# A gated delta-rule decoder layer on eight cores: a new order for its opening, its last turn, its drain and its feed-forward's end

**Profile.** The page is one execution under the profiler, slowest core; times in us unless marked ns, Lnnn a source line. Parts: engine busy times, 40 slices in busy tenths (PEclk is TensorE's granted clock), DMA queues, the critical chain, the costliest instruction groups (busy, mean ns, idle before and its releaser), DMA issues. The chain is left out here.

```text
span 310.3 us, 8561 instructions; the slowest of 8 cores (303.2 to 310.3 us)
## 1 busy us (share of the span) xinstructions
PE 278.1 (90%) x3112; PEld 225.6 (73%) x3112; DVE 228.6 (74%) x805; ACT 185.7 (60%) x519; POOL 174.4 (56%) x372
## 2 busy tenths in 40 slices
PE   7895887699999999999997999999998598998882
PEld 6685676488768777886895788778866497887761
DVE  0379678766997898889789968997898338524783
ACT  1441393846776675779578756966774418363533
POOL 7036771878297858776875978487857750000000
PEclk9798899959999999999999999999999959999999
DMA  6358004700354073308404430621001000000001
GB/s 151 111 109 224 13 1 115 229 2 0 89 186 162 3 216 107 113 12 265 159 4 111 165 108 0 210 90 47 2 0 55 16 4 3 0 0 2 0 2 34
DMA packets 20137, 24.20 MB, mean 78 GB/s; under 512 B 1696, under 2 KB 15680, under 8 KB 20096
## 3 DMA queue, kind: packets, MB, share of 16 engines
q1 hardware_dynamic: 19504, 23.47, 25.2%
q10 hardware_dynamic: 592, 0.20, 0.3%
HBM read 23.36 MB, written 0.29 MB: 76 GB/s over the span
## 5 line engine op out<-in xcount | busy, mean ns | idle before, releaser
L1045 DVE SCALAR_TENSOR_TENSOR conv<-bank,taps_w,conv 128x254 f32<-128x254 f32 (+2 forms) x192 | 76.8, 469 | 8.2 <-ACT conv L811 8.0
L469 PE MATMUL bank<-xT,w_in 128*128 128x256 f32 x256 | 66.0, 405 | 3.3 <-issue 1.6
L469 PEld LDWEIGHTS bank<-xT,w_in 128*128 128x128 f32 x256 | 49.2, 202 | 11.4 <-issue 4.5
L408 POOL TENSOR_TENSOR inv<-inv,prod 128x120 f32<-128x120 f32 (+14 forms) x120 | 46.1, 384 | 9.4
L384 POOL TENSOR_TENSOR own<-AT,half_of 32x256 f32<-32x256 f32 x32 | 28.7, 897 | 38.0 <-DVE AT L1090 29.4
L405 POOL TENSOR_TENSOR prod<-rowb,inv 128x120 f32<-128x120 f32 (+14 forms) x120 | 38.4, 320 | 16.8 <-DVE rowb L1108 0.2
L811 ACT ACTIVATE conv<-bank,taps_w 128x256 f32<-128x256 f32 x62 | 25.8, 467 | 19.1 <-PE bank L469 19.1
L654 PE MATMUL bank<-wo,xgT 128*128 128x256 f32 x128 | 30.2, 386 | 2.1 <-ACT xgT L879 2.1
L474 PE MATMUL bank<-w_in,xT 128*128 128x512 f32 x64 | 30.2, 594 | 0.0
L654 PEld LDWEIGHTS bank<-wo,xgT 128*128 128x128 f32 x128 | 23.5, 190 | 6.7 <-ACT xgT L879 3.8
L824 ACT ACTIVATE mixed<-conv 128x512 f32<-128x512 f32 x32 | 20.0, 626 | 9.0 <-DVE conv L1045 9.0
(11 more groups left out here) (201 smaller groups left out, 548.1 us busy)
## 6 DMA issues: line engine op xcount, KB each, us to landing
w_in<-L_attn_W_qkvz SPq DMA_DIRECT2D x16, 512.0 KB, 7.6
w_in<-L_attn_W_qkvz SPq DMA_DIRECT2D x16, 256.0 KB, 5.3
wo<-L_attn_W_out SPq DMA_DIRECT2D x8, 512.0 KB, 4.0
egb<-eg_scratch SPq DMA_DIRECT2D x14, 256.0 KB, 7.9
w2s<-L_ffn_w SPq DMA_DIRECT2D x1, 704.0 KB, 6.4
w1s<-L_ffn_w SPq DMA_DIRECT2D x1, 640.0 KB, 4.8
w3s<-L_ffn_w SPq DMA_DIRECT2D x1, 640.0 KB, 4.9
x_sb<-x SPq DMA_DIRECT2D x1, 256.0 KB, 3.1
```

Of the source, the lines that this page charges most:

```text
L408: pool.tensor_tensor(inv[:, :, r + 1:BASE], inv[:, :, r + 1:BASE], pr, ALU.subtract).then_inc(inv_step, 1)
L469: last = nc.tensor.matmul(bank[j % 2][:, i * TOK:(i + 1) * TOK], w_in[f.par][:, k, tile_of(j, i), :], xT[:, k, :], start=(k == 0), stop=(k ...
L1045: dve.scalar_tensor_tensor(out=z[:, seqs, s:T], in0=y[:, seqs, 0:T - s], scalar=taps_w[:, TAPS - 1 - s, ch:ch + 1], in1=z[:, seqs, s:T], o ...
```

**Starting point.**

| what | before |
|---|---|
| time, median of 3 runs | 311.46 us (308.73 to 311.55) |
| the profiled execution's own time | 312.01 us |
| span of its slowest core (core 0) | 310.3 us |
| spans of the eight cores | 303.2 to 310.3 us |
| busy: PE / DVE / ACT / POOL | 278.1 / 228.6 / 185.7 / 174.4 us |
| mean granted clock of core 0 | 0.965 |

**Reference program.**

```python
# per sequence: 128 tokens, 256 features; 16 key heads, 32 value heads of 128
qkvz = x @ W_qkvz;  b_gate, a = split(x @ W_ba)
q, k, v = split(silu(causal_conv(concat(q, k, v), conv_w)))      # 4 taps per channel
beta, g = sigmoid(b_gate), -exp(A_log) * softplus(a + dt_bias)
q, k = l2norm(q) * 128 ** -0.5, l2norm(k)
for t in range(128):                                             # gated delta rule, per value head
    S = S * exp(g[t])
    S = S + outer(k[t], (v[t] - k[t] @ S) * beta[t])
    o[t] = q[t] @ S
y = rmsnorm(o * silu(z)) * (1 + norm_weight)
x = layernorm(x + y @ W_out)
x = layernorm(x + softmax(x @ ctx.T / 16, masked) @ ctx)
x = layernorm(x + bitlinear(silu(bitlinear(x, w1)) * bitlinear(x, w3), w2))   # 8-bit rows, ternary weights
```

**Modification.** The small loads get ahead of the large ones: the value and gate columns of step 0 wait until the convolution taps have landed, the gate's bias is loaded before `A_log`, and the taps are turned before the decay and beta products. Opening, turn 0 and turn 1 get an order of their own. On VectorE the blocks of step 0 are cut out (`first_blocks`) and their rows spread before the taps of queries and values; GpSimd makes the masks and step 0's beta diagonal at once, and in all later turns makes the next diagonal before it cuts blocks. Both gates of step 0 (`project` 4 and 5) come in the opening, in banks of their own. The taps of the first value head of step 1 come after step 1's key norms and scores. In the last turn the first weights are scaled after the inverse is turned, and the blocks' merge products and their copies stand earlier; in the drain the weight turns and `keep_busy` calls move, and the last weight turns go between the last `turn_out` and the last `out_proj`. In the feed-forward's end one `keep_busy` goes, the scale `s2` is made for both sequences after both `hq`, and the down projection waits for the copies of `hT` one by one.

The diff, cut to its core:

```diff
@@ -269,6 +277,8 @@
                 for ready, tile, n, col in ((kq_ready, 0, KH, KD + f.it * KH * P), (kq_ready, KH, KH, f.it * KH * P),
                                             (vz_ready, 2 * KH, VH, 2 * KD + f.it * VH * P),
                                             (vz_ready, 4 * KH, VH, 2 * KD + VD + f.it * VH * P)):
+                    if f.it == 0 and tile == 2 * KH:
+                        sp.wait_ge(conv_in, 16)
                     sp.dma_start(w_in[p][:, :, tile:tile + n, :].rearrange("p k n c -> p k (n c)"),
                                  w_cols[:, :, col:col + n * P]).then_inc(ready[p], 16)
                 if f.it == 0:
...
                 pool.wait_ge(at_done, f.it + 1)
-                if f.it >= 1:
-                    pool.wait_ge(blk_done, f.it)
+                pool.wait_ge(blk_done, f.it)
                 if f.it >= 2:
                     pool.wait_ge(wo_scaled, f.it - 1)
+                if f.it < STEPS - 1:
+                    pool.wait_ge(diag_done, f.it + 2)
                 for q in range(NQ):
                     rows = slice(q * Q, (q + 1) * Q)
                     last = pool.tensor_tensor(own[rows].rearrange("p h n t -> p h (n t)"), AT[f.par][rows, :, rows],
...
             def one(f, b, c, a):
-                if f is not None:
+                if a is not None and a.it > 0:
+                    spread_beta(a)
+                if f is not None and f.it > 0:
                     own_blocks(f)
-                if a is not None:
-                    spread_beta(a)
-                if a is not None and a.it == 0:
-                    mask_halves()
                 if f is not None:
                     invert(f)
                 if b is not None:
                     scale_w_out(b)
...
@@ -447,7 +457,9 @@
                 if j == 2:
                     pe.wait_ge(vz_ready[f.par], 32 * (f.turn + 1))
-                if j == 0 and f.it >= 1:
+                if j == 0 and f.it == 1:
+                    pe.wait_ge(taps_done, 3 * PTAP)
+                if j == 0 and f.it >= 2:
                     pe.wait_ge(z_done, 2 * f.it - 1)
                 if j == 1:
                     pe.wait_ge(taps_done, NTAP * f.it)
@@ -457,11 +469,11 @@
                     pe.wait_ge(taps_done, NTAP * f.it + 2 * PTAP)
                     if f.it >= 1:
                         pe.wait_ge(z_done, 2 * f.it)
-                if j == 4:
+                if j == 4 and f.it >= 1:
                     pe.wait_ge(taps_done, NTAP * f.it + 3 * PTAP)
-                if j >= 4 and f.it == 0:
-                    keep_busy(5)
-                if j == 5:
+                if j == 5 and f.it == 0:
+                    pe.wait_ge(w_done, 1)
+                if j == 5 and f.it >= 1:
                     pe.wait_ge(taps_done, NTAP * (f.it + 1) + (2 * PTAP if f.it < STEPS - 1 else 0))
                 if j < NCONV:
...
@@ -636,7 +645,7 @@
                 pe.wait_ge(xg_scaled, c.it + 1)
                 for n in range(NB):
                     if c.it == STEPS - 2:
-                        pe.wait_ge(*((rhs_done, 2 * STEPS), (wt_copied, 3))[n])
+                        pe.wait_ge(*((wt_copied, 4), (xg_done, 2 * (STEPS - 1)))[n])
                     elif b is not None:
                         if n == 1:
                             pe.wait_ge(u0_set, b.it + 1)
...
             def drain(b, c):
-                turn_weights(0, 1)
                 merge16(b)
-                turn_weights(1, 3)
-                keep_busy(4, 2)
+                turn_weights(0, 3)
+                keep_busy(3, 7)
                 x32(b)
                 turn_weights(3, 4)
                 merge32(b)
-                keep_busy(4, 2)
+                keep_busy(4, 7)
                 x64(b)
                 turn_out(None, b, c)
                 merge64(b)
...
@@ -709,34 +717,70 @@
                 out_proj(c, 0)
                 turn_weights(5, 7)
                 out_proj(c, 1)
-                turn_weights(7, len(wt_all))
-                keep_busy(6, 6)
+
+            def open_sum():
+
+                nc.tensor.matmul(bank[SUM][:], ident[:], x_sb[:].rearrange("p b d -> p (b d)"), start=True, stop=False).then_inc(sum_open, 1)
+
+            def first(a):
+
+                project(a, 0)
+                project(a, 1)
+                keep_busy(6)
+                spread_decays()
+                gram(a, 0)
+                project(a, 2)
+                open_sum()
+                project(a, 4)
+                project(a, 5)
+                keep_busy(10, 6)
+
+            def second(f, a):
+
+                project(f, 3)
...
+                turn_queries(f)
+                project(a, 0)
+                project(a, 1)
+                values(f)
+                project(a, 2)
             def one(f, b, c, a):
                 if f is None and b is not None:
                     drain(b, c)
                     return
+                if f is None and a is not None:
+                    first(a)
+                    return
+                if f is not None and f.it == 0:
+                    second(f, a)
+                    return
                 if b is not None:
                     x16(b)
                 if f is not None:
-                    if f.it > 0:
-                        gram(f, 0)
+                    gram(f, 0)
...
                 if c is not None and c.it != STEPS - 3:
                     out_proj(c, 1)
                 if b is not None:
                     merge32(b)
+                if f is not None and f.it == 1:
+                    project(f, 4)
                 if c is not None and c.it == STEPS - 3:
                     out_proj(c, 1)
...
                 if b is not None:
                     x64(b)
-                if f is not None and f.it == 0:
-                    project(a, 1)
                 if f is not None:
                     values(f)
-                if a is not None and a.it != 1:
+                if a is not None:
                     project(a, 1)
                 if b is not None:
                     merge64(b)
                 if f is not None and a is None:
                     project(f, 5)
                 if a is not None:
-                    if a.it == 0:
-                        spread_decays()
-                        gram(a, 0)
                     project(a, 2)
...
-            nc.tensor.matmul(bank[SUM][:], ident[:], x_sb[:].rearrange("p b d -> p (b d)"), start=True, stop=False).then_inc(sum_open, 1)
-            pe.wait_ge(xt_copied, 1)
-
-            keep_busy(2)
-            pe.wait_ge(small_in, 48)
-            for k in range(DC):
-                last = nc.tensor.matmul(bank[3][0:HV, 0:TOK], wba[:, k, HV:2 * HV], xT[:, k, :], start=(k == 0), stop=(k == DC - 1))
-            last.then_inc(a_done, 1)
-            for b in range(NB):
-                for k in range(DC):
-                    last = nc.tensor.matmul(bank[2][:, b * HV:(b + 1) * HV], xT[:, k, b * T:(b + 1) * T],
-                                            wba[:, k, 0:HV], start=(k == 0), stop=(k == DC - 1))
-            last.then_inc(beta_done, 1)
-
             pe.wait_ge(conv_in, 16)
             for j in range(TAPS):
                 last = nc.tensor.transpose(bank[6][:, j * NCH:(j + 1) * NCH], conv_c[:].rearrange("c (p j) -> c j p", j=TAPS)[:, j, :],
                                            ident[0:NCH, 0:NCH])
             last.then_inc(taps_turned, 1)
+
+            pe.wait_ge(xt_copied, 1)
+            pe.wait_ge(wba_in, 16)
+            for k in range(DC):
+                last = nc.tensor.matmul(bank[3][0:HV, 0:TOK], wba[:, k, HV:2 * HV], xT[:, k, :], start=(k == 0), stop=(k == DC - 1))
+            last.then_inc(a_done, 1)
...
-                copy_weights(0, 2)
+                copy_weights(0, 1)
                 set_u32(b)
-                copy_weights(2, 4)
+                copy_weights(1, 4)
                 copy_out(c)
                 set_u64(b)
                 copy_weights(4, 5)
                 copy_u(b)
-                copy_weights(5, 6)
                 square_out(b)
+
+            def first(a):
+
+                silu(a, 0)
+                tap0(a, 1)
+                tap0(a, 2)
+                gate(a, 0)
+                gate(a, 1)
+                silu(a, 1)
+                tap0(a, 3)
+                silu(a, 2)
+
+            def second(f, a):
+
+                square_queries(f)
+                silu(f, 3)
+                tap0(a, 0)
+                roots(f, None)
+                tap0(a, 1)
+                right_sides(f)
+                silu(a, 0)
+                tap0(a, 2)
+                silu(a, 1)
             def one(f, b, c, a):
                 if f is None and b is not None:
                     drain(b, c)
                     return
+                if f is None and a is not None:
+                    first(a)
+                    return
+                if f is not None and f.it == 0:
+                    second(f, a)
+                    return
...
```

(126 more changed lines are left out.)

88 lines of the change are left out of this document (42 added, 46 removed).

**Forecast.** Opening bound by one chain from small loads through step 0's scores and blocks to VectorE's work before step 1's key norms; then VectorE and TensorE nearly full. 8 - 1 + 1.5 + 2 = 10.5 us, 311.5 to about 301, between 296 and 306.

**Outcome.** Run time went up by 5.6%.

| what | before | changed |
|---|---|---|
| time, median of 6 runs | 310.5 us (308.73 to 311.55) | 324.68 us (323.93 to 328.8) |
| ratio to before | | 1.0555, 95% interval 1.0486 to 1.0624 |
| spans of the eight cores, profiled execution | 303.2 to 310.3 us | 301.4 to 322.4 us |
| busy on the slowest core: PE / DVE / ACT / POOL | 278.1 / 228.6 / 185.7 / 174.4 us | 294.5 / 237.1 / 186.7 / 160.0 us |

A forecast was written before the change was run, and what follows sets the result against it.

The forecast's parts named there:

- a rival by the clock: Earlier turns: two half-clock stretches of 3 us plus 3 us of new waits leave 312 us; chance of within 1% 0.07.
- 0.9 from VectorE's work: Opening, VectorE: hands value taps (2.4 us) to the turn behind the norms, takes on about 1.5 us of blocks.
- Small loads first, 3 us: Opening: ScalarE's first operation idles 3.33 us for a bias behind the large weights; small loads ahead take 3 us off.
- Blocks on VectorE instead of GpSimd, 3.8 us: Opening: blocks straight behind the scores cut the 5.8 us to the inverse's first product to about 2.
- Key norms of step 1, 8 us earlier: End of the opening: 3 + 3.8 + 2.4 - 1.5 is 7.7, so norms about 8 us before 51.70 us.
- Turn 1 pays 1 us back: Turn 1: the moved value taps are paid back in part, in existing waits, minus 1 us of the gain.
- Drain and end, 3.5 us: Drain: earlier merge, 1.50 us idle matmuls gone, 1.5 us in all; feed-forward's end: idle matmuls gone, copies overlapped, 2 us.

**Why the prediction was wrong.**

**The main cause of the measured 5.6% is a stretch of 161 us at a granted clock of 0.81, on two to four of the eight cores, in all six of the first executions.** The length is that of the one profiled; in the other five the mean clocks, 0.85 to 0.89, speak for the same. In the profiled one, the cores that had it span 320.5 and 322.4 us and the others 301.4 to 308.0; within it a turn takes 32.7 us instead of 28.6, and the time is that of the slowest core. The prediction knew a rival by the clock, two stretches of 3 us at 0.5 that with new waits would leave 312 us, but not this one. What brought it is open. It is not in the program alone: unaltered, the same kernel took 309.89 and 310.19 us when it was measured again on two chips, with ratios of 0.9998 and 0.9987 to the kernel before, and had no such stretch in 24 executions. It is not in this change alone either: by the mean clocks it came once in 71 executions of the kernel before (four cores at 0.87 to 0.88, 327.91 us; in another, of 318.62 us, four cores stood at 0.92 to 0.94) and once in ten of the changed kernel with the old opening put back (332.4 us). Yet at the first measurement, whose chip is not on record, it came in six of six with the change and in none of six without, so that chance is a poor account there. Holding the loads of step 2 back, or filling TensorE's holes in the opening, gave ten executions each without it, but the unaltered kernel was not run beside them. The Trainium skill, "TensorE: Matmul & The Clock Gate", Part 1, names a peak-current limiter that takes a die to 13/16 of the clock once three of its cores run dense matmuls; 13/16 agrees with the 0.81 here, while the whole die does not: cores 0 and 1 had it for 161 us and cores 2 and 3 beside them never, and four cores of a die ran the kernel before without it.

**Without that stretch the change is worth nothing, where 10.5 us were forecast.** The step that failed is the opening: the key norms of step 1 were to start 8 us earlier, by 3 us from the loads, 3.8 from the blocks and 0.9 from VectorE's work, and they start when they did before. What came instead is the forecast's own rival in kind, half-clock stretches behind holes, and nearly in size. The steps one by one, from cores that did not have the long stretch:

- *Small loads first, 3 us.* This term failed. The taps landed much earlier (7.4 to 8.2 us over the eight cores of one profile each, before 10.1 to 11.1), but bias and decay factor were both there only at 6.4 to 7.6 us for 7.1 to 8.1. And the decay products now stand behind the turn of the taps, so they start at 8.1 to 8.9 us, before at 7.2 to 8.2. The work that had filled TensorE's wait had been moved away: it now idles 1.6 to 2.3 us there. The clock fell to its lower level, 1.2 GHz, for 6.8 us from 8 to 9 us on, and on one core the products behind it took 1.91 us instead of 1.05 and 5.12 instead of 3.72. The decay gate came at 16.4 to 17.6 us, before at 14.2 to 16.5. With idle matmuls in the hole it came at 14.1 to 14.7: level with the best cores of before, so even at full clock the earlier loads were worth little.
- *Blocks on VectorE instead of GpSimd, 3.8 us.* The size was about right: from the end of the scores to the first product of the inverse it is 2.6 us for 5.8, a gain of 3.2 us. But on the best core of each the scores began 3.5 us later (24.98 for 21.50 us), 2.2 of them by the gate and 1.0 by one small operation of VectorE that took 1.21 us for 0.17 while GpSimd made its diagonal. So the inverse started when it had before, at 29.2 to 30.9 us for 29.1 to 31.7.
- *Key norms of step 1, 8 us earlier.* They were not earlier at all, 49.6 to 51.6 us for 49.2 to 51.7. VectorE's blocks and row spreads now stand ahead of 12 taps, which started 7.8 us later (30.89 for 23.07). TensorE idled 4.0 us for them, fell to half clock a second time, mostly for 6.8 us, from 32 to 35 us on, and its next projection took 3.78 us. Before, it had a hole of 3.6 us some 6 us earlier, with 3.4 us at half clock on seven of eight cores and 6.8 on the other. The sum had counted only VectorE's durations. With idle matmuls in both holes of the opening the norms came at 44.9 to 45.5 us: 4 to 6 us of the 8 were there.
- *Turn 1 pays 1 us back.* This was about right: from the key norms of step 1 to those of step 2 it is 29.4 to 32.0 us, 30.2 at the median, for 27.5 to 31.0, 29.1 at the median.
- *Drain and end, 3.5 us.* The size was right, on the cores that could show it: from the last gating to the end it is mostly 38.4 us for 41.7, 1.9 us less up to the last output product and 1.4 less behind it. But the part ahead of the last gating did not gain from the earlier merge: from the last inverse to the last gating it is 19.4 to 19.6 us, and 18.9 on the cores of before that stood at full clock. And three and four of the eight cores, in two of three profiles of the changed kernel, stood at half clock for 13.7 us, in the densest part of the drain, and took 5.0 us more than their neighbours. It starts behind a hole of 2.1 us on TensorE. In the chain ahead of that hole stands one VectorE operation that took 1.97 us for 0.28 beside GpSimd's scaling of output weights; on the cores without the 13.7 us the hole is at most 1.03 us. That this operation, and not the moved idle matmuls alone, makes the hole is read from the traces; no run tried it. One such core is enough, as the slowest counts; the third profile had none, and its time, 306.79 us, was the lowest of its twelve.
- *Not in the sum:* a turn becomes longer, 28.6 us for 28.3 to 28.4. With the opening changed alone it stays at 28.3 to 28.4, with the rest changed alone it is 28.6, and of that rest only GpSimd's new order touches these turns. Over five turns that is about 1.3 us.

That holes in TensorE's work carry much of the missing gain is shown by the same kernel with idle matmuls cut to four of them (two in the opening, one in the last turn, one in the drain): 303.86 us over four runs, 1.8% under the kernel before (interval of the ratio 0.974 to 0.9898), beside 310.19 us unfilled on the same chip. A first attempt, with 68 added for the hole of 4.0 us, overran it by 3.5 us and stayed at 310.61 us. The Trainium skill says of this, on the same page and Part 1, that the throttled state is the default and "activity releases the throttle", and the traces agree for the two holes of the opening and the one of the drain: half clock follows them and goes with the filler. Elsewhere the match is looser: with all four fillers in, three of eight cores still had 6.8 us of half clock from 232 to 236 us on, and on these the late fillers overran, so that the drain took 21.9 us up to the last gating for 19.3 on the others. The sum of the steps as forecast, 10.5 us, was thus about 6 us with these holes filled.

**What to carry to other kernels.**

Before an idle-looking matmul run or an early bulk operation is moved, look what hole it fills: on this kernel holes of 1.6 to 4.0 us were followed by 6.8 to 13.7 us of TensorE at half clock, and a saved wait was paid back by the products behind it. A load that is moved up brings nothing while its users wait for another that lands when it did. A hole on TensorE can be made by a slow operation on another engine. Size a filler from the trace to the hole, in us; one that overruns stands in the chain itself. And when a kernel on eight cores is suddenly slower, list each core's clock first and run the unaltered kernel again on another chip: without that control two edits here would have passed as cures.

**What the runs showed of the hardware.**

- A granted clock of 0.81, between the two levels 0.5 and 1.0, held on a pair of cores for 161.2 us, the same on both, starting within 0.2 us of each other (43.2 and 43.4 us of their spans). By the mean clocks it was one or two pairs in the other first executions, all within cores 0 to 3 in some and across both groups of four in others.
- Three of the seven profiles with the changed opening also show a short stretch at 0.81, 3.3 to 3.5 us, again on one pair: cores 0 and 1 at 28.8 and 28.6 us in the first repeat of the unaltered kernel, 6 and 7 at 28.6 and 28.4 us in the second, 6 and 7 at 25.2 and 25.0 us with idle matmuls fitted to four holes. In the two profiles with the old opening there is none. In each case they fall some 5 us behind the key norms of step 0, where the gates' products and idle matmuls run beside the loads. That the new opening comes nearer to what trips the long stretch is a guess from this, and was not tried.
- Hole and half clock do not go together everywhere. In the kernel before TensorE idles 3.1 to 3.2 us ahead of its last product with the inverted blocks, up to 243 to 248 us, on all eight cores, and two of them stand at full clock before it and behind it. With the old opening put back one core had 10.2 us at half clock in the drain behind a hole of only 0.9 us.
- One operation on four elements a partition, 0.17 us alone, took 1.21 us on VectorE beside a GpSimd operation of 1.9 us, in the changed kernel and in its forms with added idle matmuls alike. One on 128x128, 0.28 us alone, took 1.97 us beside GpSimd's scaling of output weights. They ended 0.02 and 0.15 us behind the end of GpSimd's operation.
